# A decoder layer on eight cores: the first pack of self-attention scores in two parts, one query quarter on VectorE, the reciprocals' turn and a copy moved

**Profile.** One profiled execution on the slowest core, in us unless ns is written; L12 is line 12 of the kernel. 1 busy time (PEld: TensorE's weight loads), 2 busy tenths in 40 slices (PEclk: granted clock), 3 DMA queues, 4 the chain that ended last, 5 costly groups with the idle time before them and its releaser, 6 DMA issues.

```text
span 147.5 us, 2379 instructions; the slowest of 8 cores (146.6 to 147.5 us)
## 1 busy us (share of the span) xinstructions
PE 138.1 (94%) x810; PEld 114.2 (77%) x810; DVE 108.5 (74%) x205; ACT 105.8 (72%) x258; POOL 86.1 (58%) x88
## 2 busy tenths in 40 slices
PE   7969989989999999999999999999999999999960
PEld 5657765568888888887888888888888787879960
DVE  0442979579873785999899797788788997895433
ACT  4103889585848898899998998898899861877200
POOL 3202799996249688406662646516646773999401
PEclk9999999999999999999999999999999999999996
DMA  4899999997024499991891964927719880000002
GB/s 136 132 277 362 324 329 341 290 292 231 11 91 193 153 273 273 336 349 44 242 298 47 293 264 162 298 109 229 277 51 291 278 340 38 4 0 0 0 0 71
DMA packets 5339, 28.50 MB, mean 193 GB/s; under 512 B 592, under 2 KB 848, under 8 KB 2384
## 3 DMA queue, kind: packets, MB, share of 16 engines
q1 hardware_dynamic: 5328, 28.36, 60.8%
HBM read 28.10 MB, written 0.26 MB: 192 GB/s over the span
## 4 chain that ended last, share of the span: by engine, by line
PE 81%; DVE 6%; DMA 6%; ACT 3%; issue 1%; SPq 1%; DVEq 0%
PE bank L448 15%; PE bank L453 15%; PE bank L449 15%; PE bank L436 8%; DMA raw<-w_sq_dram 6%; PE bank L704 4%; PE bank L714 3%; PE bank L625 3%; PE bank L690 2%; PE bank L689 2%; PE bank L710 2%; PE bank L693 2%; PE bank L711 2%; PE bank L524 2%; PE bank L578 1%; ACT s_p L899 1%
## 5 line engine op out<-in xcount | busy, mean ns | idle before, releaser
L366 POOL TENSOR_TENSOR lo_w<-raw,hi_w 128x512 fp32r<-128x512 f32 (+1 forms) x53 | 70.9, 1360 | 36.1 <-DVE lo_w L1031 27.6
L854 ACT ACTIVATE hi_w<-raw 128x512 fp32r<-128x512 f32 (+1 forms) x84 | 47.3, 640 | 0.0
L1031 DVE TENSOR_TENSOR lo_w<-raw,hi_w 128x512 fp32r<-128x512 f32 x39 | 30.4, 817 | 0.0
L448 PE MATMUL bank<-hi_w,xTh 128*128 128x512 f32 (+1 forms) x52 | 20.9, 404 | 0.2 <-ACT xTh L854 0.2
L449 PE MATMUL bank<-lo_w,xTh 128*128 128x512 f32 (+1 forms) x52 | 19.9, 384 | 0.0
L453 PE MATMUL bank<-hi_w,xTl 128*128 128x512 f32 (+1 forms) x52 | 18.2, 385 | 0.0
L964 ACT ACTIVATE x_p<-bank,x_nb 128x256 f32<-128x256 f32 x32 | 14.8, 476 | 2.3 <-DVE x_nb L1186 2.2
L1186 DVE TENSOR_REDUCE x_nb<-bank 128x2 f32<-128x512 f32 x16 | 11.0, 690 | 6.2 <-PE bank L693 6.1
L448 PE MATMUL bank<-hi_w,OTh 128*128 128x512 f32 (+1 forms) x36 | 13.8, 387 | 0.0
L1031 DVE TENSOR_TENSOR PTl<-bank,PTh 128x512 fp32r<-128x512 f32 x16 | 10.7, 687 | 3.9 <-ACT PTh L854 3.9
L449 PE MATMUL bank<-lo_w,OTh 128*128 128x512 f32 (+1 forms) x36 | 13.1, 369 | 0.0
(11 more groups left out here) (154 smaller groups left out, 295.2 us busy)
## 6 DMA issues: line engine op xcount, KB each, us to landing
raw<-w_q_dram SPq DMA_DIRECT2D x8, 1024.0 KB, 11.7
raw<-w_o_dram SPq DMA_DIRECT2D x8, 1024.0 KB, 9.5
raw<-w_up_dram SPq DMA_DIRECT2D x2, 1024.0 KB, 8.1
raw<-w_dn_dram SPq DMA_DIRECT2D x2, 1024.0 KB, 8.5
raw<-w_sq_dram SPq DMA_DIRECT2D x4, 256.0 KB, 8.4
raw<-w_xk_dram SPq DMA_DIRECT2D x1, 1024.0 KB, 10.4
raw<-w_xv_dram SPq DMA_DIRECT2D x1, 1024.0 KB, 13.0
raw<-w_so_dram SPq DMA_DIRECT2D x1, 1024.0 KB, 15.4
```

Of the source, the lines that this page charges most:

```text
L366: gp.tensor_tensor(lo_w[s][:, tile(c, t)], raw[s][:, tile(c, t)], f32(hi_w[s][:, tile(c, t)]), ALU.subtract).then_inc(g_wlo, 1)
L448: pe.matmul(dst, l, hi_w[s][:, cols], start=start and n == 0, stop=False)
L854: return act.activation(dst, src, ACT.Copy, scale=scale)
L1031: return dve.tensor_tensor(dst, src, f32(hi_part), ALU.subtract)
```

**Starting point.**

- time, median of 3 (lowest to highest): 149.24 us (149.18 to 149.51)
- profiled execution, its own time / span of its slowest core: 149.3 us / 147.5 us
- TensorE busy over the span: 138.1 us (94%)
- VectorE, ScalarE, GpSimd busy: 108.5, 105.8, 86.1 us
- 40 to 60 us: TensorE busy: 20.00 us, granted clock 1.00
- 60 to 100 us: TensorE busy: 40.00 us, granted clock 1.00
- 40 us to the end: TensorE's waits that the profile puts down to another engine: 0.3 and 0.2 us
- chain that ended last, by engine: PE 81%, DVE 6%, DMA 6%, ACT 3%

**Task.**

```python
def _L0_attn_ref(x, Wq, Wk, Wv, Wo):        # H = 32 heads of 16, 8 key/value heads
    q, k, v = x @ Wq.T, x @ Wk.T, x @ Wv.T   # then split into heads
    q = q * cos + _rotate_half(q) * sin
    k = k * cos + _rotate_half(k) * sin
    scores = jnp.einsum('bhgtd,bhkd->bhgtk', qg, k) / math.sqrt(DH)
    scores = jnp.where(causal, scores, jnp.finfo(jnp.float32).min)
    attn = jax.nn.softmax(scores, axis=-1)
    return heads(jnp.einsum('bhgtk,bhkd->bhgtd', attn, v)) @ Wo.T
...
x = x + _L0_attn_ref(_layernorm(x), ...)
x = x + _L0_xattn_ref(_layernorm(x), ctx_4096, ...)   # cross-attention, 32 heads of 128
x = x + _L0_ffn_ref(_layernorm(x), ...)
return x
```

**Change tried.** The keys are turned ahead of the first two query quarters' products. The scores of the first pack are computed for the first quarter before the second quarter is turned, and ScalarE copies the two turned quarters one by one. The fourth quarter is rotated by VectorE, straight from the bank, behind the first two maxima; GpSimd and the ScalarE copy for it are left out. The third and fourth quarters are turned behind the first head's exponentials instead of the second's, and ScalarE, not VectorE, copies them to QTs. The turn of s_rep stands ahead of the last value pack.

```diff
@@ gpsimd
-            rotate(2)
+            (the same four operations for the third quarter, written out)
             gp.wait_ge(ld_ctx, 16)
             gp.tensor_copy(cTh[:], cT[:]).then_inc(g_cth, 1)
-            rotate(3)
             gp.wait_ge(g_cth, 1)
@@ tensor
-            def self_scores(js):
+            def self_scores(js, ks=(0, 1)):
...
-                for k in range(2):
+                for k in ks:
...
             pe.wait_ge(a_const, 2)
             for j in range(4):
                 mask(j)
-            pe.wait_ge(ld_sq[0], 16)
-            self_queries(0)
-
-            pe.wait_ge(ld_sq[1], 16)
-            self_queries(1)
-
             pe.wait_ge(v_krot, 1)
             (four turns of k_pad into bank 6)
             op.then_inc(pe_skT, 1)
+            pe.wait_ge(ld_sq[0], 16)
+            self_queries(0)
+            pe.wait_ge(ld_sq[1], 16)
+            self_queries(1)
             pe.wait_ge(v_qrot, 1)
             turn_self_queries(0)
             pe.wait_ge(ld_sq[2], 16)
             self_queries(2, (0, 1))
+
+            pe.wait_ge(a_Kbd, 1)
+            pe.wait_ge(a_QTs, 1)
+            self_scores((0, 1, 2, 3), (0,))
             pe.wait_ge(v_qrot, 2)
             turn_self_queries(1)
             self_queries(2, (2, 3))
-            pe.wait_ge(a_QTs, 1)
-            pe.wait_ge(a_Kbd, 1)
-            self_scores((0, 1, 2, 3))
+            pe.wait_ge(a_QTs, 2)
+            self_scores((0, 1, 2, 3), (1,))
             pe.wait_ge(ld_sq[3], 16)
             self_queries(3)
@@ in self_turn
-                    pe.wait_ge(*((a_Kbd, 1), (a_q1, 2))[j])
+                    pe.wait_ge(*((a_Kbd, 1), (v_qrot, 3))[j])
@@ in self_values, pack 0
-                    pe.wait_ge(v_QTs, 1)
+                    pe.wait_ge(a_QTs, 3)
@@ in the loop over the heads j
+                if j == 0:
+                    pe.wait_ge(g_qrot, 1)
+                    turn_self_queries(2)
+                    pe.wait_ge(v_qrot, 3)
+                    turn_self_queries(3)
                 if j == 1:
-                    for k in (2, 3):
-                        pe.wait_ge(g_qrot, k - 1)
-                        turn_self_queries(k)
-                    pe.wait_ge(v_QTs, 1)
+                    pe.wait_ge(a_QTs, 3)
                     self_scores((4, 5))
...
-            self_values(1)
             pe.wait_ge(v_srec, 1)
             turn(bank[4], s_rep, SG, pe_srec)
+            self_values(1)
@@ scalar
-            act.wait_ge(pe_sqT, 2)
-            copy(QTs[:, 0:2, :], bank[0][:, 0:KEYS]...).then_inc(a_QTs, 1)
-            quarter(2)
+            for k in range(2):
+                act.wait_ge(pe_sqT, k + 1)
+                copy(QTs[:, k, :], bank[0][:, k * P:(k + 1) * P]).then_inc(a_QTs, 1)
+            act.wait_ge(pe_sq, 3)
+            copy(rope_a[:, 2 * P:3 * P], bank[2][:, 0:P]).then_inc(a_q1, 1)
...
             self_probs(0)
-            quarter(3)
             for j in range(SKV):
                 if j + 1 < SKV:
                     self_probs(j + 1)
                 if j == 0:
+                    act.wait_ge(pe_sqT, 4)
+                    copy(QTs[:, 2:4, :], bank[0][:, KEYS:]...).then_inc(a_QTs, 1)
@@ vector
-            for k in range(2):
+            def rotate_queries(n, k):
                 cols = slice(k * P, (k + 1) * P)
                 dve.wait_ge(pe_sq, k + 1)
-                rotate(bank[(0, 5)[k]][:, 0:P], rope_a[:, cols], rope_b[:, cols], SKV, 2 * SD)
-                dve.wait_ge(v_rope, 6 + 3 * k)
+                rotate(bank[(0, 5, 5)[n]][:, 0:P], rope_a[:, cols], rope_b[:, cols], SKV, 2 * SD)
+                dve.wait_ge(v_rope, 6 + 3 * n)
                 dve.tensor_tensor(q_rot[:, cols], ..., ALU.add).then_inc(v_qrot, 1)
+
+            rotate_queries(0, 0)
+            rotate_queries(1, 1)
...
             self_max(0)
             self_max(1)
+            rotate_queries(2, 3)
             for j in range(SKV):
...
-                if j == 1:
-                    dve.wait_ge(pe_sqT, 4)
-                    dve.tensor_copy(QTs[:, 2:4, :], bank[0][:, KEYS:]...).then_inc(v_QTs, 1)
```

More of the change, by code:

```diff
@@ L251, in decoder_layer @@
             "pe_sq", "pe_sk", "pe_sv", "v_rope", "v_qrot", "v_krot", "a_vs"))
-        pe_sqT, pe_skT, a_QTs, v_QTs, a_Kbd = (sem(n) for n in ("pe_sqT", "pe_skT", "a_QTs", "v_QTs", "a_Kbd"))
+        pe_sqT, pe_skT, a_QTs, a_Kbd = (sem(n) for n in ("pe_sqT", "pe_skT", "a_QTs", "a_Kbd"))
         pe_s, v_smax, a_sexp, v_ssum, pe_sPT, a_sPT, v_sPT, pe_spv, v_srec, pe_srec, a_srec = (sem(n) for n in (
@@ L369, in _ @@
             HD = SD // 2
[L371 to L381, removed]
-                                 ALU.mult).then_inc(g_rope, 1)
-                gp.wait_ge(g_rope, done + 3)
-                gp.tensor_tensor(r3, q3, b3, ALU.add).then_inc(g_qrot, 1)
-            rotate(2)
+            q3, b3, r3 = (t[:, 2 * P:3 * P].rearrange("p (h d) -> p h d", d=SD) for t in (rope_a, rope_b, q_rot))
+            gp.wait_ge(a_q1, 1)
+            for n in range(2):
+                sin3 = rope_n[:, 3 * SD + n * HD:3 * SD + (n + 1) * HD].unsqueeze(1).to_broadcast([P, SKV, HD])
+                gp.tensor_tensor(b3[:, :, n * HD:(n + 1) * HD], q3[:, :, (1 - n) * HD:(2 - n) * HD], sin3,
+                                 ALU.mult).then_inc(g_rope, 1)
+            gp.wait_ge(g_rope, 2)
+            gp.tensor_tensor(q3, q3, rope_n[:, 2 * SD:3 * SD].unsqueeze(1).to_broadcast([P, SKV, SD]),
+                             ALU.mult).then_inc(g_rope, 1)
+            gp.wait_ge(g_rope, 3)
+            gp.tensor_tensor(r3, q3, b3, ALU.add).then_inc(g_qrot, 1)
             gp.wait_ge(ld_ctx, 16)
             gp.tensor_copy(cTh[:], cT[:]).then_inc(g_cth, 1)
-            rotate(3)
             gp.wait_ge(g_cth, 1)
@@ L880, in _ @@
             copy(Kbd[:], bank[6][:].rearrange("p (n e k) -> p n e k", n=2, e=2)).then_inc(a_Kbd, 1)
-            def quarter(k):
-                act.wait_ge(pe_sq, k + 1)
-                copy(rope_a[:, k * P:(k + 1) * P], bank[(2, 5)[k - 2]][:, 0:P]).then_inc(a_q1, 1)
-            act.wait_ge(pe_sqT, 2)
-            copy(QTs[:, 0:2, :], bank[0][:, 0:KEYS].rearrange("p (k n) -> p k n", n=P)).then_inc(a_QTs, 1)
-            quarter(2)
+            for k in range(2):
[3 more added lines that the diff above has]
+            copy(rope_a[:, 2 * P:3 * P], bank[2][:, 0:P]).then_inc(a_q1, 1)
             def self_probs(j):
@@ L909, in _ @@
                 if j == 0:
+                    act.wait_ge(pe_sqT, 4)
+                    copy(QTs[:, 2:4, :], bank[0][:, KEYS:].rearrange("p (k n) -> p k n", n=P)).then_inc(a_QTs, 1)
                     act.wait_ge(pe_sv, 1)
@@ L1119, in _ @@
                     self_sum(j)
-                if j == 1:
-                    dve.wait_ge(pe_sqT, 4)
-                    dve.tensor_copy(QTs[:, 2:4, :], bank[0][:, KEYS:].rearrange("p (k n) -> p k n", n=P)).then_inc(v_QTs, 1)
                 if j == SKV - 2:
```

**Predicted.** Until about 31 us a relay between TensorE, ScalarE and VectorE, from 40 us TensorE busy, so OT_f's readiness counts: 0.8 + 0.6 = 1.4 us, less 0.1 absorbed later, gives 1.3 us, that is 147.9 us, range 147.2 to 148.8.

**Effect.** About level: a run takes 0.48% less time than it did.

The changed kernel takes 148.61 us (median of 6 runs; lowest 148.34) against 149.26 us for the kernel before in the same comparison: ratio 0.9952, 95% interval 0.9938 to 0.9965. Two of the six runs (161.37 and 165.23 us) had cores at a lower granted clock, 0.82 to 0.85; the other four took 148.34 to 148.61 us, and the ratios in this document leave such runs out. The medians differ by 0.65 us in the first series and 0.86 in the second; by the ratios the change is worth 0.7 us, about half of the 1.3 us forecast.

The account below looks back on a forecast made before the run.

Parts of the forecast that it names:

- three steps: Self-attention up to OT_f: first maximum 0.5 us, about 0.8 with the middle included, and 0.6 at the end; sum 1.4.
- small deduction: Behind OT_f: 0.1 us taken off for what later stages absorb, VectorE's splits competing with GpSimd ahead of the residual.
- The failed step: First pack of scores: keys turned in TensorE's wait, half the scores beside the second quarter's rotation; first maximum 0.5 us earlier.
- The end: Before OT_f: s_rep's turn ahead lets ScalarE's copy run beside the value product, only that product awaited; 0.6 us.
- the rival: Maxima and sums: VectorE becomes the limit, TensorE waits for late s_rep; 149.6 us; slower by over 0.2% had chance 0.05.
- The middle: Second pack of scores: fourth quarter on VectorE, start near 17.9 instead of 19.33 us; about 0.8 us, first 0.5 included.

Follow-up runs that it names:

- first series: Changed kernel against the kernel before, six runs: 148.61 against 149.26 us, ratio 0.9952; the second series, twelve more runs: 148.52 against 149.38 us, ratio 0.9953.

**Why the prediction was right in direction and range, and twice too large in size.**

The forecast was 147.9 us, 1.3 us faster, as 0.5 us at the first maximum that grow to 0.8 by the second pack, and 0.6 us at the end, less 0.1. Measured were 148.61 us and, in more runs, 148.52, which is 0.7 us faster. The sum was made of three steps and a small deduction; one step failed, and the deduction had no counterpart.

**The failed step: the first maximum, forecast 0.5 us earlier, came 0.78 us later** against the keys' rotation. The forecast said that turning the keys first fills TensorE's wait for the second query quarter's weights. That wait was read from the slowest core alone, where it was 1.18 us. On six of the eight cores of that same execution there is none: both query products run in one piece of 1.95 to 2.15 us and begin about 0.07 us after VectorE starts the keys' last addition. There TensorE would wait at another place, for VectorE's rotation of the queries, and the old position of the turns filled it. Turning the keys first costs the wait for the rotation and the turns themselves: with this alone changed in the kernel before, the first query product began at 0.84 instead of 0.07 us, the time behind it did not shrink at all (4.89 and 4.88 us), OT_f came 0.78 us later, and the kernel took 149.61 us, ratio 1.0027. The forecast also had half of the scores product run beside the second quarter's rotation. It wins nothing: whole or in two parts, the first maximum comes 4.89 us after the query product, since the first half stands in TensorE's queue ahead of the second quarter's turn and starts it 0.54 us later.

**The end was right.** Turning the reciprocals ahead of the last value product was forecast at 0.6 us. With that turn alone put back in the changed kernel, OT_f comes 0.72 us later and what follows takes 0.26 us more, and the kernel takes 149.47 us, the time of the kernel before (ratio 1.0004). Without this move the other moves together bring nothing. But it doesn't stand alone: with this turn ahead and only the first pack's scores put back into one piece, the gain is gone as well (149.59 us, ratio 1.0007), for the reason told under the rival.

**The middle was right in what survives.** The forecast had the second pack of scores earlier, by the fourth quarter's rotation on VectorE, with ScalarE's added copy keeping all but 0.3 us of it. Measured: the second pack starts 0.97 us earlier after the first maximum (3.78 instead of 4.75 us), TensorE then waits for the exponentials, and with the reciprocals' turn put back 0.33 us of it are left at OT_f (15.69 instead of 16.02 us from the first maximum). No run undoes the middle's moves one by one, so which of them brings the 0.33 us stays open.

**Nothing is absorbed later**: from OT_f to the end it takes 116.92 us before and after, where the forecast took off 0.1 us for VectorE's splits of weights in competition with GpSimd. The competition is there, though: with the reciprocals' turn put back, VectorE's two subtractions behind OT_f took 3.40 instead of 2.46 us.

**The main cause of the outcome.** On a core whose weights come in time 1.05 us are gained between the first maximum and OT_f (0.72 by the reciprocals' turn, 0.33 by the rest) and 0.78 us are paid for turning the keys first. That leaves 0.27 us (20.97 to 20.70 us from the keys' rotation to OT_f). The chip gains 0.7 us, about 0.4 more, since its time is that of the slowest of eight cores. In the kernel before, some cores wait for their query weights, and the slowest core is 0.65 to 0.70 us above the median one. With the query products 0.77 us later such a delay is mostly hidden: turning the keys first, alone, cut this gap in the kernel before to 0.28 us, and putting the turns back in the changed kernel raised it from 0.32 to 0.70. In one of the kernels with the keys turned first the gap is 0.55 us, so other things move it too. And the median core falls by 0.5 us (146.80 to 146.30), more than the 0.27 us of the traces, which are of one execution each. So that late weights are hidden is well supported; that this makes up the whole 0.4 us is not shown.

**What was luck.** With 0.27 us the time would have been 149.0 us, above the range of 147.2 to 148.8. That 148.61 us fell into it, near its upper end, is owed to an effect that the forecast didn't name.

**The rival** named in the prediction, VectorE as the limit so that TensorE waits for s_rep, with 149.6 us, did not happen in the changed kernel (the turn of s_rep shows no wait) but is close by. With the first pack's scores in one piece GpSimd's work came about 0.5 us earlier, its subtraction met VectorE's copy to s_rep, the copy took 1.32 instead of 0.47 us, TensorE waited 0.61 us for it, and the kernel took 149.59 us. There TensorE waits as the rival had it, but it is GpSimd's subtraction that makes VectorE late, and not the added rotation: with GpSimd held until s_rep was written, the copy took 0.43 us and OT_f came 0.82 us earlier.

**What to carry to other kernels.**

Before filling a wait of the slowest core, look whether the other cores have it: a wait for data that lands at another time on every core is no place for work, and the core that the profile shows may be the only one with it. In an in-order queue, work moved ahead of a product brings its own wait with it; put it where the queue waits anyway. And when one engine's work shifts by half a microsecond, look at what it then runs beside.

**What the runs showed of the hardware.**

VectorE's instructions grew two to four times when they met GpSimd's subtractions on the same memory: the copy to s_rep 1.32 instead of 0.43 to 0.47 us, an addition of 128x128 from 0.31 to 1.15 us, two subtractions of 128x512 behind OT_f took 2.46 to 3.49 us, by the kernel, and 1.28 us where GpSimd wasn't subtracting. Beside GpSimd's casts the same copy took 0.47 us. The Trainium skill, "SBUF — State Buffer", section "Who interferes with whom", puts it as: "Issue order, not op shape, decides who blocks." In the runs with a long copy or addition, GpSimd's subtraction had begun first, which agrees.

The eight cores of one execution differ in when their loads land. In that of the kernel before, the first query product began 8.66 to 9.29 us after the start of the span on seven cores, and on the eighth, which began at 8.24 us, TensorE then waited 1.18 us for the second quarter's weights. Which core was the slowest changed from execution to execution.
